# An edge convolution in a chain of graph layers: the sums of its turnings on TensorE, the copies on ScalarE a group ahead, zero rows for edges whose source has no incoming edge

### What does this kernel compute?

```python
R = relu(abs_distances[:, None] @ w1 + b1) @ w2 + b2     # 25000 x 64 @ 64 x 384
Y = spherical_harmonics(rel_vec)
Fj = features[src]
for i, (mo, lo) in enumerate(RS):
    acc = zeros((E, mo, 2 * lo + 1))
    for j, (mi, li) in enumerate(RS):
        Rb = R[:, r_off:r_off + sz].reshape(E, mo, mi, n_lf)
        Fb = Fj[:, F_OFFS[j]:F_OFFS[j + 1]].reshape(E, mi, 2 * li + 1)
        for k, lf in enumerate(range(abs(lo - li), lo + li + 1)):
            acc = acc + NORM[i] * einsum('euv,ef,evi,ofi->euo', Rb[..., k], Yf, Fb, C)
    msg_blocks.append(acc.reshape(E, -1))
out = zeros((N, 32)).at[dst].add(concatenate(msg_blocks))
```

### What does the change do?

Edges whose source has no incoming edge now gather a row of zeros (one of 128 behind each table, the one of their partition), and the mask goes. The three addends of both turnings are summed by TensorE, as three products with the identity into one PSUM bank. ScalarE copies these sums to the features and to the output columns, with the negated copy and the copy of the scalar features. The features of a group are prepared while the group before it is worked on, from two buffers. The weights' products contract 128 rows, of which those past the bias row are zero.

```diff
-    tables = [nc.dram_tensor(f"edge_table_{i}", (E, D), F32).ap() for i in range(5)]
+    tables = [nc.dram_tensor(f"edge_table_{i}", (E + P, D), F32).ap() for i in range(5)]
...
-        w2c_sb = sb("w2c_sb", [HID + 1, R_DIM])
+        w2c_sb = sb("w2c_sb", [P, R_DIM])
...
-        hid = [bufN[0:HID + 1, (2 + i) * C7 * P:(3 + i) * C7 * P] for i in range(2)]
+        hid = [bufN[:, (2 + i) * C7 * P:(3 + i) * C7 * P] for i in range(2)]
...
+        *feats, turned_in = rooms(bufN, 4 * C7 * P, (U, FW), (U, FW), (U, 3, MULT, 3))
+        feats = [t.rearrange("p (c f) -> p c f", f=FW) for t in feats]
+        sums = [t.rearrange("p (c m u) -> p c m u", c=U, u=MULT)
+                for t in rooms(ring_rows[:].rearrange("p h r -> p (h r)"), 0, *[(U, 4, MULT)] * 2)]
+        *prods, turned_out = rooms(bufB, 9 * T, *[(2, 8 * MM)] * 3, (3, U, MULT, 3))
+        prods = [t.rearrange("p (c k) -> p c k", c=2) for t in prods]
+        UV = U * 3 * MULT
+        turned_ps, out_ps = ps[:, 6, 0:UV], ps[:, 7, 0:UV]
...
-            with pe.Fori(0, GROUPS) as i:
-                for k in range(U):
-                    if k % C7 == 0:
-                        pe.wait_ge(hid_ready, 2 * i + k // C7 + 1)
+            def weights(i, par, ks):
+                for k in ks:
+                    s, c = k // C7, k % C7
+                    if c == 0:
+                        pe.wait_ge(hid_ready, 2 * i + s + 1)
                     if k % 2 == 0:
-                        back = (k - 6) // 2 + 1 if k >= 6 else (0, -2, -1)[k // 2]
+                        q = k // 2
+                        back = q - 2 if q >= 3 else ((-1, 0, -2), (-2, -1, 0))[par][q]
                         pe.wait_ge(r_used, (i + 1) * (U // 2) + back)
-                    s, c = k // C7, k % C7
-                    mm(ps[:, k % 6, 0:R_DIM], hid[s][:, c * P:(c + 1) * P], w2c_sb[:],
+                    mm(ps[:, 2 * ((k // 2 + par) % 3) + k % 2, 0:R_DIM], hid[s][:, c * P:(c + 1) * P], w2c_sb[:],
                        start=True, stop=True).then_inc(r_ready, 1)
                     if c == C7 - 1:
                         pe.wait_ge(r_ready, (2 * i + s + 1) * C7)
                         pe.sem_inc(hid_free, 1)
+            def sum_in(i):
+                pe.wait_ge(turned_in_ready, 3 * i + 3)
+                for k in range(3):
+                    ins = mm(turned_ps, id_sb[:], turned_in.rearrange("p (f i) -> p f i", i=3)[:, :, k],
+                             start=k == 0, stop=k == 2)
+                ins.then_inc(turned_in_summed, 1)
+            def sum_out(i):
+                pe.wait_ge(turned_out_ready, 3 * i + 3)
+                for m in range(3):
+                    ins = mm(out_ps, id_sb[:], turned_out[:, m * UV:(m + 1) * UV], start=m == 0, stop=m == 2)
+                ins.then_inc(turned_out_summed, 1)
+            def conv_group(i, par):
+                weights(i, par, range(6, 10))
+                sum_in(i + 1)
+                weights(i, par, range(10, U))
+                weights(i + 1, 1 - par, range(6))
+                sum_out(i)
+            sum_in(0)
+            weights(0, 0, range(6))
+            with pe.Fori(0, GROUPS // 2 - 1) as i:
+                for h in range(2):
+                    conv_group(2 * i + h, h)
+            conv_group(GROUPS - 2, 0)
+            weights(GROUPS - 1, 1, range(6, U))
+            pe.wait_ge(columns_out, GROUPS - 1)
+            sum_out(GROUPS - 1)
...
+            for t in tables:
+                act_e.dma_start(t[E:E + P, :], zeros[:, 0:D]).then_inc(zeroed, 16)
...
-            with act_e.Fori(0, T // C7 // 2) as i:
-                for s in range(2):
-                    act_e.wait_ge(wrow_in[s], 16 * (i + 1))
-                    act_e.wait_ge(hid_free, 2 * i + s + 1)
-                    A(hid[s][0:HID, :], wrow[s], ACT.Relu, bias=b1_sb[:, 0:1], scale=w1_sb[:, 0:1]).then_inc(hid_ready, 1)
-                    act_e.wait_ge(hid_ready, 2 * i + s + 1)
-                    act_e.dma_start(wrow[s], wt_rows[bass.ds(2 * i + s + 2, 1)].rearrange("a c -> (a c)")
-                                    .partition_broadcast(HID)).then_inc(wrow_in[s], 16)
+            def conv_hidden(i, s):
+                act_e.wait_ge(wrow_in[s], 16 * (i + 1))
+                act_e.wait_ge(hid_free, 2 * i + s + 1)
+                A(hid[s][0:HID, :], wrow[s], ACT.Relu, bias=b1_sb[:, 0:1], scale=w1_sb[:, 0:1]).then_inc(hid_ready, 1)
+                act_e.wait_ge(hid_ready, 2 * i + s + 1)
+                act_e.dma_start(wrow[s], wt_rows[bass.ds(2 * i + s + 2, 1)].rearrange("a c -> (a c)")
+                                .partition_broadcast(HID)).then_inc(wrow_in[s], 16)
+            def conv_feats(i, par):
+                act_e.wait_ge(turned_in_summed, i + 1)
+                by_col = turned_ps.rearrange("p (c f) -> p c f", c=U)
+                A(feats[par][:, :, MULT:4 * MULT], by_col, ACT.Copy)
+                A(feats[par][:, :, 4 * MULT:FW], by_col[:, :, MULT:2 * MULT], ACT.Copy, scale=-1.0)
+                A(feats[par][:, :, 0:MULT], xs[:, bass.ds(i * U, U), 0:MULT], ACT.Copy).then_inc(feats_ready, 1)
+            def conv_out(i, par):
+                act_e.wait_ge(turned_out_summed, i + 1)
+                out_c = A_dj[:, :, bass.ds(i * U, U)]
+                A(out_c[:, 0:MULT, :].rearrange("p u c -> p c u"), sums[par][:, :, 0, :], ACT.Copy)
+                A(out_c[:, MULT:D, :].rearrange("p w c -> p c w"), out_ps.rearrange("p (c w) -> p c w", c=U),
+                  ACT.Copy).then_inc(columns_out, 1)
+            def conv_act(i, par):
+                conv_hidden(i + 1, 0)
+                conv_feats(i + 1, 1 - par)
+                conv_hidden(i + 1, 1)
+                conv_out(i, par)
+            conv_hidden(0, 0)
+            conv_feats(0, 0)
+            conv_hidden(0, 1)
+            with act_e.Fori(0, GROUPS // 2 - 1) as i:
+                for h in range(2):
+                    conv_act(2 * i + h, h)
+            conv_act(GROUPS - 2, 0)
+            conv_out(GROUPS - 1, 1)
...
-            link(V.tensor_tensor(ta[:], G_rec[:, :, D], slot_f[:], ALU.subtract))
-            link(V.tensor_tensor(ta[:], ta[:], act[:], ALU.mult))
-            link(V.tensor_tensor(ta[:], ta[:], slot_f[:], ALU.add))
+            link(V.scalar_tensor_tensor(out=ta[:], in0=G_rec[:, :, D], scalar=zero_row[:, 0:1], in1=act[:],
+                                        op0=ALU.subtract, op1=ALU.mult))
+            link(V.tensor_scalar(ta[:], ta[:], zero_row[:, 0:1], None, ALU.add))
...
+                link(V.memset(t[HID:P, :], 0.0))
...
+            def turn_in(group, h, note, settle):
+                dve.wait_ge(landed[h], 8 * U * (group - h) + 16 * U)
+                cols = bass.ds(group * U, U)
+                xg = xs[:, cols, :]
+                note(V.tensor_tensor(xg, xg, G_jd[:, cols, :], ALU.add))
+                settle()
+                for m in range(3):
+                    V.tensor_tensor(turned_5[:, :, m], xg[:, :, MULT:D].rearrange("p j (v i) -> p j v i", i=3),
+                                    frame[:, cols][:, :, m, :].unsqueeze(2).to_broadcast([P, U, MULT, 3]),
+                                    ALU.mult).then_inc(turned_in_ready, 1)
+            def conv_group(group, h, base, ahead=True):
...
+                dve.wait_ge(feats_ready, group + 1)
+                dve.sem_inc(dve_tick, 1)
+                multiply(0)
+                for q in range(PAIRS):
+                    if q + 1 < PAIRS:
+                        multiply(q + 1)
+                    settle(multiplied[q])
+                    dve.sem_inc(r_used, 1)
+                    summed[q] = note(V.tensor_reduce(
+                        sums[h][:, 2 * q:2 * q + 2].rearrange("p c m u -> p c (m u)"),
+                        prods[q % 3].rearrange("p c (k f) -> p c k f", f=2 * MULT), AX.X, ALU.add))
+                    if q == 1 and ahead:
+                        turn_in(group + 1, 1 - h, note, settle)
+                settle()
+                for m in range(3):
+                    V.tensor_tensor(out_5[:, m], sums[h][:, :, 1 + m, :].unsqueeze(3).to_broadcast([P, U, MULT, 3]),
+                                    frame[:, bass.ds(group * U, U)][:, :, m, :].unsqueeze(2).to_broadcast([P, U, MULT, 3]),
+                                    ALU.mult).then_inc(turned_out_ready, 1)
...
-                    dve.wait_ge(landed[h], 16 * U * i + 16 * U)
-                    dve.sem_inc(dve_tick, 1)
-                    cols = bass.ds(first_col, U)
-                    xg = xs[:, cols, :]
-                    fr = frame[:, cols]
-                    note(V.tensor_tensor(from_g, G_jd[:, cols, :], act[:, cols].unsqueeze(2).to_broadcast([P, U, D]),
-                                         ALU.mult))
-                    settle()
-                    note(V.tensor_tensor(xg, xg, from_g, ALU.add))
-                    settle()
-                    for m in range(3):
```

(149 more changed lines are left out.)

### What does the profiler show before the change?

How to read it: one execution, slowest core, us unless ns; L and a number is a source line. 1 busy time by engine, 2 the same in 40 slices (tenths; PEclk the granted TensorE clock), 3 DMA queues, 4 the chain that set the end, 5 groups by cost and what they waited for, 6 DMA issues and landing times.

```text
span 2199.9 us, 11501 instructions
## 1 busy us (share of the span) xinstructions
PE 803.9 (37%) x2563; PEld 409.1 (19%) x2563; DVE 1345.4 (61%) x1900; ACT 363.9 (17%) x467; POOL 1294.3 (59%) x1261
## 2 busy tenths in 40 slices
PE   9717999901001610000037777770000882000000
PEld 2203555401001200000013333330000661000000
DVE  9926888687212259955989999999913911390000
ACT  0044665530000001200011001000200451010000
POOL 7845777777777785671057776000573057367776
PEclk9958999955555755555555555555555896555555
DMA  3194444341000121101021111000101010100000
GB/s 106 26 390 142 115 110 120 96 161 59 5 12 5 13 67 31 45 13 62 0 87 33 31 30 29 21 13 12 56 12 65 32 36 13 64 9 13 12 13 11
DMA packets 62534, 119.45 MB, mean 54 GB/s; under 512 B 25821, under 2 KB 45662, under 8 KB 60070
## 3 DMA queue, kind: packets, MB, share of 16 engines
q1 hardware_dynamic: 12118, 59.49, 6.9%
q0 software_dynamic: 40064, 18.67, 6.1%
q10 hardware_dynamic: 10320, 40.98, 5.1%
HBM read 61.47 MB, written 57.58 MB: 54 GB/s over the span
## 4 chain that ended last, share of the span: by engine, by line
POOL 52%; issue 19%; DVE 17%; PE 5%; DMA 5%; ACT 1%; DVEq 0%; SPq 0%; POOLq 0%; ACTq 0%; PEldq 0%
POOL bufG L633 9%; POOL out L720 9%; POOL bufG L711 8%; POOL bufG L641 6%; POOL xd L622 6%; POOL landing L646 6%; PE ps L735 4%; POOL cand_feeders L641 3%; DMA xs<-in_x 2%; DVE bufB L2078 1%; POOL messages L646 1%; DVE bufB L1390 1%; POOL short_slots L646 1%; DVE bufA L1378 1%; POOL e_t L641 1%
## 5 line engine op out<-in xcount | busy, mean ns | idle before, releaser
L641 POOL DMA_INDIRECT bufG<-edge_table,x_src_i x138 | 132.8, 962 | 355.8 <-DMA edge_table<-xd 213.6
L899 PE MATMUL ps<-w2c_sb,bufN 65*128 65x384 f32 x392 | 266.2, 864 | 146.1 <-DVEq L2089 75.8
L711 POOL DMA_INDIRECT bufG<-edge_table,src_slot_i x196 | 192.1, 980 | 173.3 <-DMA edge_table<-xd 112.3
L622 POOL DMA_INDIRECT xd<-in_x,dst_i x196 | 249.7, 1274 | 61.6 <-issue 59.1
L633 POOL DMA_INDIRECT bufG<-node_records,src_i x196 | 199.8, 1020 | 97.7 <-issue 62.4
L720 POOL DMA_INDIRECT out<-xd,node_i x196 | 196.1, 1000 | 103.5 <-issue 62.1
L899 PEld LDWEIGHTS ps<-w2c_sb,bufN 65*128 65x128 f32 x392 | 124.7, 331 | 286.5 <-issue 179.8
L646 POOL DMA_INDIRECT landing<-bufG,x_own_i x138 | 133.9, 970 | 42.1 <-issue 42.1
L1480 DVE TENSOR_TENSOR xs<-xs,bufG 128x1344 f32<-128x1344 f32 (+1 forms) x15 | 22.0, 1465 | 192.5 <-DMA bufG<-landing 191.2
L816 PE MATMUL ps<-bufB,link_f 128*128 128x32 f32 x10 | 3.2, 411 | 349.9 <-DVEq L1552 265.2
L2090 DVE TENSOR_REDUCE bufN<-bufB 128x64 f32<-128x1024 f32 x98 | 117.4, 1210 | 0.0
(11 more groups left out here) (458 smaller groups left out, 2185.6 us busy)
## 6 DMA issues: line engine op xcount, KB each, us to landing
bufB<-in_x ACTq DMA_DIRECT2D x27, 512.0 KB
out<-bufB ACTq DMA_DIRECT2D x25, 512.0 KB, 2.7
edge_table<-xd SPq DMA_DIRECT2D x12, 672.0 KB, 3.0
bufG<-landing SPq DMA_DIRECT2D x12, 672.0 KB, 5.9
node_records<-bufA SPq DMA_DIRECT2D x4, 1700.0 KB, 9.8
node_records<-bufG SPq DMA_DIRECT2D x4, 1700.0 KB, 10.1
bufN<-in_wt_cols ACTq DMA_DIRECT2D x30, 224.0 KB, 3.4
bufG<-in_x SPq DMA_DIRECT2D x4, 1600.0 KB, 12.5
```

The source lines that it names most:

```text
L622: pool.indirect_dma_start(xd[:, c, :], None, x[0:NR, :], bass.IndirectOffsetOnAxis(ap=dst_i[:, c:c + 1], axis=0)).then_inc(xd_landed if c ...
L641: pool.indirect_dma_start(dest(c), None, table, bass.IndirectOffsetOnAxis(ap=idx[:, c:c + 1], axis=0)).then_inc(landed, 16)
L711: pool.indirect_dma_start(bufG[:, c * D:(c + 1) * D], None, tables[2], bass.IndirectOffsetOnAxis(ap=src_slot_i[:, c:c + 1], axis=0)).then_inc(
L899: mm(ps[:, k % 6, 0:R_DIM], hid[s][:, c * P:(c + 1) * P], w2c_sb[:], start=True, stop=True).then_inc(r_ready, 1)
```

### What were the times without the change?

| | |
|---|---|
| profiled execution | 2201.67 us, span 2199.9 us |
| VectorE busy | 1345.4 us (61%) |
| GpSimd busy | 1294.3 us (59%) |
| TensorE matmul busy | 803.9 us (37%), weights of the convolution 266.2 us (392 records, two for a product, 864 ns each) |
| ScalarE busy | 363.9 us (17%), hidden layer of the convolution 31.7 us (28, 1134 ns each) |
| from 1200 to 1300 us | VectorE 94.78 us busy, TensorE 75.43, GpSimd 74.58, ScalarE 9.07 |

### What was expected?

The prediction took VectorE to bound the stage, at 25.1 us for each of 14 groups. From 60 us saved, some coming back at the edges, it kept about 47 us and expected 2155 us, between 2143 and 2178.

### Faster or slower?

Faster: a run takes 2.2% less time than it did.

The changed kernel takes 2154.61 us (median of four runs, 2153.33 to 2156.09) against 2202.64 us for the kernel before in the same comparison: ratio 0.9783, 95% interval 0.9766 to 0.9800. That is 48 us less, 2.2%.

The account below looks back on a forecast made before the run.

Parts of the forecast that it names:

- Work off VectorE: Convolution groups: mask, long reductions, copies and negation leave VectorE, 4.3 us a group, 60 us in all, leaving 20.8 us.
- the hand-over hides: Convolution groups: at full clock TensorE needs 12.5 us a group and hides behind VectorE; no separate saving given.
- The edges: Stage ends: first group waits about 4 us more, second group's rows take 18 us against 15, last columns some 3 us.
- The longer memsets: Before the first group: the longer memsets fall into the 6.84 us wait for the first rows.
- The sum: Whole kernel: of 60 us saved, about 47 us remain after the edges, and everything behind the scan moves up by that.
- TensorE's clock: Convolution products: 128 rows instead of 65 lift the clock from 0.50 to full, so TensorE needs 12.5 us a group.
- How it would have ended slower: Convolution groups: clock stays at half despite 128 rows, some 26 us a group, about 2216 us; chance of slower 0.07.

### Why was the prediction right?

The main cause: the convolution is bound by VectorE, the change takes 4.6 of the 25.1 us of each of 14 groups off it, and TensorE and ScalarE do that work a group ahead, where VectorE doesn't wait for it. The stage from the first gathered rows to the scan went from 351.5 to 300.7 us, and the kernel from 2202.6 to 2154.6 us. The prediction was 2155 us. The mechanism was right; that the time came within 0.4 us is partly luck, as the sum below shows.

- **Work off VectorE: right, a little too small.** 20.8 us a group were predicted, 4.3 less than before; 20.5 were measured, 4.6 less. The three products of the turning out, which now write in order, take 1.34 us in place of 1.53. The mask alone, removed from the kernel before by rows of zeros, is worth 11.1 us (2191.0 against 2202.1). The Trainium skill (Perfetto Trace Analysis, Optimizing Scalar/DVE Operations) says that moving work to ScalarE may make sense where VectorE is saturated. This trace agrees (VectorE 95 of 100 us busy before, ScalarE 9), but only together with the next point.
- **That the hand-over hides: right, and worth the whole gain.** With the same instructions, but the turning in put behind the turning out of the group before, the kernel took 2203.7 us: VectorE stood 59.5 us in 13 groups for the sums and the copies. The prediction took the hiding for granted and gave it no number of its own.
- **The edges: right in kind, too small.** The first group was to wait about 4 us more for its sum and products, the second 3 us for its rows, and the end 3 us for the last columns, 10 us together; VectorE waited 5.18, 3.50 and 4.72 us, 13.4 together. The longer memsets did fall into the wait for the first rows, of which 5.28 us were left.
- **The sum: a slip and luck.** The prediction's terms, 60 us saved less 10 at the edges, make 50 us, but it went on with 47, which gave the 2155. Measured were 64.0 us less 13.4, 50.7 in the stage; 2.3 us of these were lost outside the stage in the profiles, where the prediction had put nothing. The slip stood in for that loss; by its own terms it would have said 2152 us.
- **TensorE's clock: right that the gain hangs on it, wrong on what lifts it.** The prediction read the clock of 0.50 as that of products of 65 rows, took the change of the weights' products to 128 rows for what lifts it, and thought that a TensorE that becomes the limit grows busier and so likelier to get its clock. With these products on 65 rows again the kernel took 2154.8 us: clock 0.77, no loss. With the sums, too, on 64 rows, it took 2239.5 us: TensorE 97% busy over the stage, clock 0.50 throughout, 27.2 us a group. So a busy engine alone didn't get the higher level here, and the sums, which have 128 rows in any case, were enough. The wider products bring the clock from 0.77 to 0.9 and no time.
- **How it would have ended slower: the limit was real, its condition did not come.** Had the clock stayed at half, 26 us a group and 2216 us were estimated; 27.2 us and 2239.5 us were measured with no product on 128 rows. A sum's six records alone took 3.73 us there, where 6 x 0.57 = 3.4 had been reckoned, and the 2216 us had no room for the edges.

The Trainium skill (TensorE: Matmul & The Clock Gate, Part 1: The HAM clock gate) says that the lower clock is the default and that activity releases it, judged by how busy TensorE is. The measurements here differ from that on one point, and they decide: at 97% busy with products of 64 and 65 rows only, the clock stayed at 0.50 through the whole stage, and it rose to 0.77 when 12 of 40 records in a group had 128 rows. Had the busy share alone released it, the kernel with no product on 128 rows would have taken about 2155 us (an estimate from the 2154.8 us with the sums on 128 rows) and not 2239.5.

### What carries over to other kernels?

Work moved off a saturated engine pays only if that engine doesn't have to wait for the result; fetching it a stage later is one way. Here the change gave 48 us with the results made a group ahead, and nothing with the same instructions in turn (2203.7 us). Before loading an engine that looks idle, cost its new share at the clock that the profile grants it; with 12 more records TensorE needed 27.2 us a group at half clock, more than VectorE's 25.1 before. Where products contract few rows and the clock is at its lower level, try them with zero rows up to 128. In this kernel that lifted the clock but gave no time (2154.6 against 2154.8 us, and 2203.9 against 2202.1 in the kernel before), as VectorE was the limit; where TensorE was the limit, sums on 128 in place of 64 rows were worth 85 us.

### What did the runs show of the hardware?

- The granted clock of the convolution went with the rows that its products contract, at equal columns and counts: all on 128 rows about 0.9 (TensorE 75% busy), only the sums on 128 rows 0.77 (88%), none on 128 rows 0.50 (98%). In the kernel before, the weights' products on 128 rows, those past the bias row zero, brought 0.75 with TensorE 57% busy, where 65 rows stood at 0.50 with 75%.
- With the weights' products on 65 rows and the sums on 128, the clock also fell with no pause of TensorE: through eight records of 65 rows and a sum it was busy all the time, and the clock went from 0.71 to 0.50 (us, then busy us and count of PE, PEld, DVE, ACT, POOL, the granted clock, DMA share, GB/s):

```profile
1230.30:1234.00 3.70, 3.70 (x8) 1.85 (x9) 3.67 (x6) 0.00 (x0) 2.88 (x3) 0.71 0.29 75
1234.00:1237.40 3.40, 3.40 (x7) 2.08 (x7) 3.40 (x8) 0.00 (x0) 2.69 (x3) 0.50 0.07 15
```

- In the changed kernel the clock falls once in a group. TensorE's timeline (start us, us, instruction and count, idle before) and the windows over it:

```profile
1235.96 2.20 PE L927 MATMUL ps<-w2c_sb,bufN 128*128 128x384 f32 x6 [0.29 <-PE ps L927]
1241.17 3.63 PE L937 MATMUL ps<-bufN,id_sb 128*128 128x336 f32 x6 [3.01 <-DVE bufN L2111]
1244.63 2.75 PE L927 MATMUL ps<-w2c_sb,bufN 128*128 128x384 f32 x8
```

```profile
1238.20:1241.10 2.90, 0.00 (x0) 0.00 (x0) 2.70 (x6) 0.00 (x0) 2.20 (x3) 0.97 0.33 90
1241.10:1244.60 3.50, 3.43 (x6) 2.12 (x7) 3.50 (x8) 0.00 (x0) 2.72 (x3) 0.53 0.08 14
1244.60:1247.50 2.90, 2.78 (x9) 1.34 (x7) 2.66 (x6) 0.79 (x3) 2.16 (x3) 1.00 0.06 11
```

  After 3.0 us without a product the sum runs at 0.53 (L937, the turning in), and the products behind it at 1.00 again. The sum takes 3.63 us for six records there, the other sum of the group, which follows a pause of 0.7 to 1.8 us, 1.96 us for six as wide at 1.00. This is the clock, not the stride of three that the first one reads with: the last group's sum, which reads in order, took 3.52 us, with the clock at 0.50 for the first 2.9 us of it.
- Rows cost no time at one level of the clock: six records of 64 rows and 336 columns took 3.73 us at 0.50 (no product on 128 rows), and the first group's six of 128 rows in the changed kernel 3.73 us at 0.50.
